# Where GpSimd's selector tables, bias tables and first weight splits run in a four-layer gated attention and expert kernel

### Which function is being tuned?

```python
def sparsemax(x):
    x = x - jnp.max(x, axis=-1, keepdims=True)
    zs = -jnp.sort(-x, axis=-1)
    rho = jnp.arange(1, L + 1, dtype=x.dtype)
    cssv = jnp.cumsum(zs, axis=-1) - 1.0
    support = zs > cssv / rho
    k = jnp.maximum(jnp.sum(support, axis=-1, keepdims=True), 1)
    tau = jnp.take_along_axis(cssv, k - 1, axis=-1) / k.astype(x.dtype)
    return jnp.clip(x - tau, 0.0)
...
scores = jnp.einsum('bhqd,bhkd->bhqk', qh, kh) * scale     # 16 heads of 8
out = jnp.einsum('bhqk,bhkd->bhqd', sparsemax(scores), vh)
...
x = x + jnp.tanh(g_xattn[0]) * _L0_xattn_ref(_layernorm(x), ctx, ctx, ...)
x = x + jnp.tanh(g_ffn[0]) * _L0_ffn_ref(_layernorm(x), ...)
```

### What was edited?

The tables of batches 4 to 7 get memory of their own, so that they no longer wait for a slot: `qm_late` lies over `kt`, `cm`, `qb` and `zq`, which are joined into one tile and last read when the second guess matmul is done (`r2_ps`), and `gm_late` over the layer norm's `lnv`. All eight batches' tables are made one behind the other. The first weight splits wait for all of the loop's indicators (`in_s`) beside the last `gaps`. The bias and mask tables for later layers (`tables()`) move from behind the selector tables to behind those splits.

```diff
-            kt = sb_sparse("kt", [SK, B, 128], BF16)
-            cm = sb_sparse("cm", [128, B, 128], BF16)
-            qb = sb_sparse("qb", [128, T], BF16)
-            zq = sb_sparse("zq", [128, T], BF16)
+            turned = sb_sparse("turned", [128, 4, 1024], BF16)
+            kt, cm = (turned[:, i, :].rearrange("p (b d) -> p b d", b=B) for i in range(2))
+            qb, zq = (turned[:, 2 + i, :] for i in range(2))
+            qm_late = turned[:].rearrange("p a n -> p (a n)").bitcast(F32).rearrange("p (b j s) -> p b j s", b=4, j=4)
             gm = sb_sparse("gm", [128, 4, 4, 128], BF16)
+            gm_late = lnv[:].rearrange("p a n -> p (a n)").bitcast(BF16).rearrange("p (b j s) -> p b j s", b=4, j=4)
...
 def gaps(b, u):                                            # TensorE
-    pe.matmul(ps[0:SK, i, :], kc[rows, b, :], qm[rows, b % 4, :, :]...)
+    pe.matmul(ps[0:SK, i, :], kc[rows, b, :], (qm if b < 4 else qm_late)[rows, b % 4, :, :]...)
-    m = pe.matmul(ps[0:SK, i, :], minusb[rows, :], gm[rows, b % 4, :, :]...)
+    m = pe.matmul(ps[0:SK, i, :], minusb[rows, :], (gm if b < 4 else gm_late)[rows, b % 4, :, :]...)
...
 def sparse_guess(b):                                       # GpSimd
     g.wait_ge(gd_s, b // 4 + 1)
-    if b >= 4:
-        for s in st_ps:
-            g.wait_ge(s, b - 3)
-    g.tensor_tensor(gm[:, b % 4, :, :], ...)
+    g.tensor_tensor((gm if b < 4 else gm_late)[:, b % 4, :, :], ...)
...
 def sparse_queries(b):                                     # GpSimd
     g.wait_ge(qall_s, b // 4 + 1)
     if b >= 4:
-        for s in st_ps:
-            g.wait_ge(s, b - 3)
-    g.tensor_tensor(qm[:, b % 4, :, :], ...)
+        g.wait_ge(r2_ps, 2)
+    g.tensor_tensor((qm if b < 4 else qm_late)[:, b % 4, :, :], ...)
...
 def split_layer(l):                                        # GpSimd
     if l:
         g.wait_ge(y_s, B * l + 2)
     else:
         for s in st_ps:
             g.wait_ge(s, B)
+        for s in in_s:
+            g.wait_ge(s, B * EVALS)
     for p in range(2):
         split_weights(l, p, 0)
+    if l == 0:
+        tables()
     low_second_half(l)
...
 for b in range(4, B):
     sparse_queries(b)
     sparse_guess(b)
-tables()
 g.wait_ge(ld_cx, 16)
```

More of the change, by code:

```diff
@@ L648, in keys_squared @@
                 for b in range(B):
-                    m = pe.matmul(ps[:, b // 4, b % 4 * 128:b % 4 * 128 + 128], kt[:, b, :], kt[:, b, :], start=True, stop=True)
+                    m = pe.matmul(ps[:, b // 4, b % 4 * 128:b % 4 * 128 + 128], kt[0:SK, b, :], kt[0:SK, b, :], start=True, stop=True)
                     if b % 4 == 3:
@@ L670, in gaps @@
                     rows = slice(32 * i, 32 * i + 32)
-                    pe.matmul(ps[0:SK, i, :], kc[rows, b, :], qm[rows, b % 4, :, :].rearrange("p j s -> p (j s)"), start=True, stop=False)
+                    pe.matmul(ps[0:SK, i, :], kc[rows, b, :], (qm if b < 4 else qm_late)[rows, b % 4, :, :].rearrange("p j s -> p (j s)"), start=True, stop=False)
                 pe.wait_ge(gm_s, b + 1)
@@ L674, in gaps @@
                     rows = slice(32 * i, 32 * i + 32)
-                    m = pe.matmul(ps[0:SK, i, :], minusb[rows, :], gm[rows, b % 4, :, :].rearrange("p j s -> p (j s)"), start=False, stop=True)
+                    m = pe.matmul(ps[0:SK, i, :], minusb[rows, :], (gm if b < 4 else gm_late)[rows, b % 4, :, :].rearrange("p j s -> p (j s)"), start=False, stop=True)
                 m.then_inc(st_ps[u], 1)
@@ L1202, in sparse_queries @@
                 act.wait_ge(kt_ps, 1)
-                act.activation(kt[:, 0:4, :], ps[0:SK, 2, :], ACT.Copy).then_inc(kta_s, 1)
+                act.activation(kt[0:SK, 0:4, :], ps[0:SK, 2, :], ACT.Copy).then_inc(kta_s, 1)
                 for h in range(2):
@@ L1476, in sparse_guess @@
                 g.wait_ge(gd_s, b // 4 + 1)
-                if b >= 4:
-                    for s in st_ps:
-                        g.wait_ge(s, b - 3)
-                g.tensor_tensor(gm[:, b % 4, :, :], sd[:, b * S:b * S + S].unsqueeze(1).to_broadcast([128, 4, 128]),
+                g.tensor_tensor((gm if b < 4 else gm_late)[:, b % 4, :, :], sd[:, b * S:b * S + S].unsqueeze(1).to_broadcast([128, 4, 128]),
                                 pick1.unsqueeze(2).to_broadcast([128, 4, 128]), ALU.mult).then_inc(gm_s, 1)
@@ L1494, in sparse_queries @@
                 if b >= 4:
-                    for s in st_ps:
-                        g.wait_ge(s, b - 3)
-                g.tensor_tensor(qm[:, b % 4, :, :], qall[:, b * S:b * S + S].unsqueeze(1).to_broadcast([128, 4, 128]),
+                    g.wait_ge(r2_ps, 2)
+                g.tensor_tensor((qm if b < 4 else qm_late)[:, b % 4, :, :], qall[:, b * S:b * S + S].unsqueeze(1).to_broadcast([128, 4, 128]),
                                 picks.unsqueeze(2).to_broadcast([128, 4, 128]), ALU.mult).then_inc(qm_s, 1)
@@ L1762, in sparse_guess @@
                 v.wait_ge(kt_ps, 2)
-                v.tensor_copy(kt[:, 4:8, :], ps[0:SK, 3, :]).then_inc(ktv_s, 1)
+                v.tensor_copy(kt[0:SK, 4:8, :], ps[0:SK, 3, :]).then_inc(ktv_s, 1)
                 for h in range(2):
```

### Where does the old version spend its time?

How to read it: one execution, slowest core, us unless ns; L and a number is a source line. 1 busy time by engine, 2 the same in 40 slices (tenths; PEclk the granted TensorE clock), 3 DMA queues, 4 the chain that set the end, 5 groups by cost and what they waited for, 6 DMA issues and landing times.

```text
span 947.5 us, 15244 instructions
## 1 busy us (share of the span) xinstructions
PE 884.8 (93%) x5290; PEld 606.2 (64%) x5290; DVE 633.7 (67%) x901; ACT 515.1 (54%) x899; POOL 322.6 (34%) x275
## 2 busy tenths in 40 slices
PE   6989998989999899799999999998999999879998
PEld 3444544557777476588888558785775478646665
DVE  4576666278896566578877556655997588345654
ACT  5565675555664455365565534445666266535654
POOL 5302003025551435346553002241771043405551
PEclk9799998799999999899999998999999999979999
DMA  7000001001101000201101000010101000101100
GB/s 274 2 1 2 2 1 52 1 1 50 50 18 49 1 1 2 67 34 33 66 0 34 0 1 2 1 35 1 50 17 45 0 2 1 45 1 45 45 0 22
DMA packets 7114, 24.96 MB, mean 26 GB/s; under 512 B 1424, under 2 KB 1808, under 8 KB 6800
## 3 DMA queue, kind: packets, MB, share of 16 engines
q1 hardware_dynamic: 7056, 24.19, 7.6%
HBM read 23.66 MB, written 0.52 MB: 26 GB/s over the span
## 4 chain that ended last, share of the span: by engine, by line
PE 76%; DVE 14%; ACT 5%; issue 3%; DVEq 1%; DMA 0%; POOL 0%; ACTq 0%; SPq 0%
PE ps L958 8%; PE ps L960 8%; PE ps L959 8%; PE ps L978 4%; PE ps L980 4%; PE ps L979 4%; PE ps L516 3%; PE ps L975 3%; DVE ib L1792 3%; PE ps L498 3%; PE ps L468 2%; PE ps L567 2%; PE ps L705 2%; PE ps L546 2%; PE ps L866 1%
## 5 line engine op out<-in xcount | busy, mean ns | idle before, releaser
L2070 DVE TENSOR_TENSOR hl<-hb,hh 128x512 fp32r<-128x512 f32 x176 | 175.3, 996 | 15.2 <-ACT hh L1396 14.7
L958 PE MATMUL ps<-xh,Wh 128*128 128x512 f32 x352 | 166.3, 472 | 11.2 <-DVE hb L2054 6.6
L960 PE MATMUL ps<-xh,Wl 128*128 128x512 f32 x352 | 139.6, 397 | 0.0
L959 PE MATMUL ps<-xl,Wh 128*128 128x512 f32 x352 | 139.1, 395 | 0.0
L1376 ACT ACTIVATE gs<-ps 128x512 f32<-128x512 f32 x112 | 66.8, 599 | 91.0 <-PE ps L960 91.0
L1538 POOL CAST Wh<-W 128x512 fp32r<-128x512 f32 (+2 forms) x64 | 47.4, 741 | 201.8 <-PE ps L960 119.5
L2054 DVE TENSOR_TENSOR hb<-ps,gs 128x512 f32<-128x512 f32 x112 | 77.1, 688 | 41.9 <-ACT gs L1376 40.0
L1396 ACT ACTIVATE hh<-hb 128x512 fp32r<-128x512 f32 x160 | 99.8, 623 | 4.0 <-DVE hb L2054 2.8
L1548 POOL TENSOR_TENSOR x<-x,tt 128x512 f32<-128x512 f32 x56 | 78.2, 1397 | 61.8 <-DVE tt L2085 31.9
L1456 POOL TENSOR_TENSOR pw<-pw,col 128x1232 f32<-128x1232 f32 (+1 forms) x16 | 41.4, 2587 | 158.1 <-DVE col L1708 158.1
L1540 POOL TENSOR_TENSOR Wl<-W,Wh 128x512 fp32r<-128x512 f32 (+2 forms) x64 | 93.5, 1460 | 5.1
(11 more groups left out here) (269 smaller groups left out, 1679.7 us busy)
## 6 DMA issues: line engine op xcount, KB each, us to landing
W<-in_w SPq DMA_DIRECT2D x8, 768.0 KB, 4.3
W<-in_w SPq DMA_DIRECT2D x8, 576.0 KB, 3.8
W<-in_w SPq DMA_DIRECT2D x8, 512.0 KB, 3.3
W<-in_w SPq DMA_DIRECT2D x8, 384.0 KB, 3.0
wa<-in_wa SPq DMA_DIRECT2D x1, 2048.0 KB, 10.2
wa<-in_wa SPq DMA_DIRECT2D x1, 1024.0 KB, 12.2
x<-in_x SPq DMA_DIRECT2D x1, 512.0 KB, 3.8
wa<-in_wa SPq DMA_DIRECT2D x2, 256.0 KB, 4.3
```

The costliest lines, as they stand in the source:

```text
L958: pe.matmul(o, Wh[p][:, ws], xh[:, hs], start=True, stop=False)
L959: pe.matmul(o, Wh[p][:, ws], xl[:, hs], start=False, stop=False)
L960: m = pe.matmul(o, Wl[p][:, ws], xh[:, hs], start=False, stop=True)
L2070: v.tensor_tensor(hl[:, i % 4, :], hb[:, i % 4, :], hh[:, i % 4, :].bitcast(F32), ALU.subtract).then_inc(hl_s, 1)
```

### How fast was the old version?

| | |
|---|---|
| median of 3 runs | 948.67 us (946.03 to 950.93) |
| profiled execution, its own time | 949.43 us |
| span of its trace | 947.5 us |
| mean granted TensorE clock | 0.966 of full speed |
| busy in the whole span | TensorE 93%, VectorE 67%, ScalarE 54%, GpSimd 34% |
| the indicator L1792 on the chain that ended last | 3% of the span |

### Did it help?

Faster: a run takes 1.4% less time than it did.

The changed kernel took 934.78 us (median of 4 runs, 926.69 to 937.61) beside 947.35 us for the kernel before on the same chip (median of 4, 941.58 to 950.93). The ratio is 0.9858 with a 95% interval of 0.9818 to 0.9898: 12.6 us less by the medians. A median here is over all executions of a kernel and a ratio leaves out those in a slower state of the chip (over 1.5% above the kernel's fastest), so the two can differ a little. The profiled execution took 934.92 us; its span (first to last instruction) is 933.1 us at a mean granted TensorE clock of 0.979 of full speed, against 947.5 us at 0.966.

A forecast was written before the change was run, and what follows sets the result against it. The first attention's chain through TensorE, ScalarE and VectorE was taken to be held by GpSimd: 1.5 + 1 + 7.6 + 4 - 1.6 = 12.5 us off 948.67, so 936.2, taken as 937.0 us; range 932.0 to 943.5.

The forecast's parts named there:

- An indicator waits for the whole GpSimd operation: First attention's loop: VectorE's indicator cannot run until the GpSimd operation under way ends; one took 2.11 us instead of 0.69.
- The clock's fall is the larger part: Last batch, beside the weight splits: 7.6 us to gain, about 3 from stretched indicators, the rest from TensorE's low clock.
- The tail, 4 us: Stage behind the loop, 17.70 us at clock 0.82: estimated 4 us less at full clock.
- The tables of batches 1 to 3, 2.5 us: Table operations no longer holding indicators: 1.5 us gained in batch 3, an estimated 1 us in batches 1 and 2 together.
- The cost in batch 0, 1.6 us: Six more table operations run in batch 0, each of three indicators held by about half an operation: 1.6 us added.
- The way to a slower kernel: Batch 0's low clock lasts through batches 1 and 2, some 3.7 us each: about 952 us; no separate chance given.

### Why was the prediction right?

**The main cause.** The kernel became 12.6 us faster (947.35 to 934.78 us, ratio 0.9858) because the first weight splits no longer run beside the last batch of the sparse attention's loop. There, long GpSimd operations held VectorE's indicator, TensorE waited for it, and its clock fell to half for about 20 us, to the end of the batch and some 6 us into the stage behind the loop. In the traces the last batch, up to its last positive part, went from 22.82 to 15.25 us and the tail (from there to the first expert matmul) from 17.70 to 14.62: 10.65 of the 11.75 us that the stages up to the first expert matmul gave. With only the splits moved the kernel took 939.22 us beside 947.05 (ratio 0.9902, 0.9864 to 0.994); with only the tables moved, 948.14 (1.0028, 0.9987 to 1.0069).

**An indicator waits for the whole GpSimd operation: right.** The prediction read this from one indicator of 2.11 us instead of 0.69, which began inside a subtraction of 1.82 us. It ended 0.54 us after that subtraction, and two indicators that each met a table operation in batch 0 of the changed kernel ended 0.56 and 0.54 us after the end of theirs. An indicator that only ran slower beside GpSimd would not end at such a fixed distance. With the same splits cut into pieces of 128 columns at their old place, that indicator took 0.86 us and the last batch's part 15.95, at a clock of 1.00, though GpSimd was busy longer. VectorE's reads of PSUM beside GpSimd (L1787, 0.67 to 0.69 us) are not held. The Trainium skill, SBUF — State Buffer, section Who interferes with whom, says that VectorE's two-port modes and GpSimd share one pair of ports, and that the one that comes second blocks for the whole instruction. The traces agree, in both directions: GpSimd's table operations grew from 1.04 to 1.48 us beside indicators.

**The clock's fall is the larger part: right, and now shown.** The prediction put about 3 us of the last batch's 7.6 down to stretched indicators and the rest to a lower clock. The four held indicators were 3.0 us too long, the batch 7.6. In the changed kernel with GpSimd idle until the last indicator and VectorE given 2.4 us of dummy work in front of three of the indicators, the part took 22.22 us at 0.69, the tail 17.78, and the kernel 9.65 us more than the changed one (944.43 against 934.78). So it was TensorE's idle time that lowered the clock here, not GpSimd's activity or the weights' transfer. How much idle time it takes is not settled: in batch 3 a wait of 0.56 us was followed by half the clock in one trace, and the same wait in the kernel before was not. The Trainium skill, TensorE: Matmul & The Clock Gate, section HAM oscillation — how this bites in real kernels, tells of a kernel whose waits for a DMA between groups of matmuls, about 3 to 5 us each, take the clock down again. The trace of the kernel before agrees in kind, but with shorter waits: 0.96 and 1.27 us of wait for held indicators (at L686) were followed by sums of 1.08 us where full clock gives 0.64.

**The tail, 4 us: right in kind, 0.9 us too large.** The prediction had the tail gain 4 us at full clock and called the splits and bias tables free there. It gained 3.08 us with the clock at 1.00 throughout; with the bias tables not moved into it the tail took the same 14.62 us.

**The tables of batches 1 to 3, 2.5 us: right in the stages** (2.39 us in the trace, 1.38 of it in batch 3), but alone it was not seen in the time. Executions of the kernel with the tables part alone differed by 7.3 us in the second attention's start, by the clock alone, and whether the tables part makes that low clock more frequent is open.

**The cost in batch 0, 1.6 us: the term that was mis-sized.** With six more table operations beside it, batch 0 grew by 0.28 us. The prediction let each of three indicators wait for half a table operation; they were held by 0.20, 0.05 and 0.38 us, because of where they happened to fall, and part of that was not on the chain. The way to a slower kernel, the low clock of batch 0 lasting into batches 1 and 2, did not come: batch 1 ran at 1.00 in each execution traced.

**The sum is better than its terms.** The prediction added up to 12.5 us off 948.67, gave 0.8 back for a tail that might keep some low clock, and said 937.0; measured were 934.78 us, 12.6 less than 947.35. That is partly luck: a cost 1.3 us too large in batch 0 and a gain 0.9 us too large in the tail nearly cancel. One trace against one trace, 11.75 us of the 14.4 us between the spans lie in front of the experts, after a start that was 1.00 us later, and 2.65 behind, in code that wasn't changed.

### What carries over to other kernels?

In a loop whose chain passes through a VectorE operation from SBUF to SBUF, look at what GpSimd does beside it and how long each single operation is: work that isn't needed yet belongs behind the last such operation, and where it can't move, short pieces do nearly as well in that stage (15.95 us for the part against 15.25; whole kernels 941.36 us with the pieces and 939.22 with the splits moved). Price a hold not by its own length but by what it does to TensorE's clock, by comparing the stage with an undisturbed twin of it in the same trace. Before crediting one or two microseconds to a part of a change, look at whether the clock of untouched stages varies by more than that.

### What did the runs show of the hardware that was not expected?

- 2.4 us of extra VectorE work in one batch cost the kernel 9.65 us, with nothing else added.
- In batch 3 a wait of 0.56 us, behind a held indicator of 1.26 us, left the clock at 1.00 in two traces (17.71 us for the batch) and was followed by half the clock in a third (25.38 us at 0.60). It is not shown what else decides it.
- Pieces cost GpSimd time of their own: three subtractions of 128x128 with no indicator beside them took 1.29 us, where one of 128x384 takes 0.99.
- Once down, the clock stayed at half for about 20 us, from 159 us on in the kernel before (TensorE busy for 13.88 of the first 14.17 us) and from 158 us on with dummy work on VectorE.
- In one of three traces of the kernel with the tables part alone batch 0 ran at a clock of 1.00 instead of 0.66 on average and took 17.32 us instead of 20.2 to 20.4; what decides it was not tried.
